# Rows of a routed expert layer added to the output by a scattering transfer per block, and a sixth weight buffer for the layer before

## The diff under test

In layer 1 the residual rows R1 are stored to the output as soon as the first block's load is issued. A table of two words per slot (the token's row, and its gate) is scattered to DRAM and loaded back, one column pair per block. For each block VectorE adds the bias, multiplies by the gates into a tile of its own, and GpSimd issues an indirect transfer that adds these rows to the output in DRAM; empty slots have a row number out of bounds. The store of each block's result, the ten gathers, the last pass over R1 and the stores behind it are gone. GpSimd issues an expert's weight loads behind the adding scatter of the last block of the expert two before it. In layer 0 a sixth weight buffer is made of two free regions, the graph weights are loaded at expert 8 and not at 12, the degrees are counted behind experts 12 and 13, and the residual addition of y goes from GpSimd to ScalarE, behind the router. Some semaphores are merged; that part is cut here.

```diff
@@ -101,7 +101,8 @@
         if e + 2 < E0:
             g += [("einT", e + 2, i) for i in range(2)]
         g += [("hT", e)] + [("eo", e, i) for i in range(2)]
-    g += [("deg",)]
+        if e == E0 - 4:
+            g += [("deg",)]
...
@@ -371,15 +372,20 @@
         hT = RTt[:, 2688:3072].rearrange("p (c n) -> p c n", c=F0C)
         oE = [RTt[:, 3072 + 768 * i:3840 + 768 * i] for i in range(2)]
         EW = [CTt[:, 6250:10858], wk(0, 4608), wk(6500, 4608), wk(11108, 4608), R2t[:, 0:4608]]
-        wiE = [w[:, 0:2304].rearrange("p (k n) -> p k n", k=KD) for w in EW]
-        woE = [w[:, 2304:4608].rearrange("p (c n) -> p c n", c=F0C) for w in EW]
+        wiE = [w.rearrange("p (k n) -> p k n", k=KD) for w in [w[:, 0:2304] for w in EW] + [RTt[:, 4608:6912]]]
+        woE = [w.rearrange("p (c n) -> p c n", c=F0C) for w in [w[:, 2304:4608] for w in EW] + [R2t[:, 4608:6912]]]
+        buffers0 = [0, 1, 2, 3, 4, 5, 1, 2, 3, 4, 5, 1, 2, 3, 5, 1]
+        assert len(buffers0) == E0
 
         def place0(e):
-
-            return 1 + (e - 1) % 4 if e else 0
+            return buffers0[e]
 
         def loads0(e):
-            return 32 * ((e - 1) // 4 + 1 if e else 1)
+            return 32 * buffers0[:e + 1].count(buffers0[e])
+
+        def user0(e):
+
+            return max((n for n in range(e) if buffers0[n] == buffers0[e]), default=None)
 
...
@@ -418,8 +424,15 @@
         first1 = wk(9560, 9)
         first_i = WK[:, 9570:9579].bitcast(I32)
         slot1 = WK[:, 9580:9590].bitcast(I32)
-        tick = wk(9592, 1)
-        gath1 = [R2[0:TP, t, :] for t in range(T)]
+        tick = wk(9592, 4)
+        gated = wk(10000, 768)
+        meta = wk(10800, 20, "p (t two) -> p t two", t=T)
+        meta_i = WK[:, 10800:10820].bitcast(I32).rearrange("p (t two) -> p t two", t=T)
+        token_i = WK[:, 10820:10830].bitcast(I32)
+        block_meta = wk(10832, 2 * (MAXB + 1))
+        block_meta_i = WK[:, 10832:10832 + 2 * (MAXB + 1)].bitcast(I32)
+        token_b = WK[:, 10870:10871].bitcast(I32)
+        no_token = wk(10880, 2 * (MAXB + 1))
...
             weights_of(4)
+            weights_of(5)
             for e in range(0, E0, 2):
                 after("eo", e, 1)
                 if e + 4 < E0:
                     tokens_of(e + 4)
-                for n in (e + 4, e + 5):
-                    if 4 < n < E0:
+                for n in range(E0):
+                    if user0(n) in (e, e + 1):
                         weights_of(n)
-                if e == 12:
+                if e == 8:
                     load(gW_in, kchunks(Wg1), "in_gW")
...
+            sp.wait_ge(sem("zeros_set"), 2)
+            load(scr_meta1.rearrange("(p r) two -> p (r two)", p=128), no_token, "slots_zeroed")
             sp.wait_ge(sem("scattered1"), 16 * T)
             load(xb, scr_in1[0:BLK, :], "in_xb")
+            sp.wait_ge(sem("m1_rows"), T)
+            for t in range(T):
+                sp.dma_start(out[t * TP:(t + 1) * TP, :], R1[0:TP, t, :]).then_inc(sem("out_stored"), 16)
+            sp.wait_ge(sem("scattered2"), 16 * (T - 1))
+            sp.wait_ge(sem("block_stored"), 16)
+            with nc.allow_non_contiguous_dma(reason="two words per slot"):
+                load(block_meta.rearrange("p (b two) -> p b two", two=2), scr_meta1.rearrange("(b p) two -> p b two", p=BLK), "in_meta")
             blocks = sp.value_load(first_i[0:1, E1:E1 + 1], min_val=E1, max_val=MAXB)
             with sp.Fori(1, blocks + 1) as b:
                 sp.wait_ge(sem("block_turned"), b)
                 sp.dma_start(xb, scr_in1[bass.ds(b * BLK, BLK), :]).then_inc(sem("in_xb"), 16)
-            for t in range(T):
-                sp.wait_ge(sem("out_rows"), t + 1)
-                sp.dma_start(out[t * TP:(t + 1) * TP, :], R1[0:TP, t, :]).then_inc(sem("out_stored"), 16)
-            sp.wait_ge(sem("out_stored"), 16 * T)
...
@@ -938,6 +957,16 @@
             mm(ps[0:TP, 0:160], upto[0:TP, 0:TP], oh, True, True)
             close(mm(ps[0:TP, 160:320], ones[0:TP, 0:TP], oh, True, True))
 
+            def degrees():
+                pe.wait_ge(sem("counts_split"), T)
+                pe.wait_ge(sem("consts"), 5)
+                ps = group("deg")
+                for t in range(T):
+                    for j in range(T):
+                        for a in range(2):
+                            ins = mm(ps[0:TP, t:t + 1], CT2[a][0:TP, j, t * TP:(t + 1) * TP], one16[0:TP, 0:1], j + a == 0, j + a == T)
+                close(ins)
+
...
@@ -971,15 +1000,8 @@
                         for d in range(2):
                             ins = mm(ps[half(d), 0:HALF], hT[:, c, half(d)], woE[place0(e + d)][:, c, i * HALF:(i + 1) * HALF], c == 0, c == F0C - 1)
                     close(ins)
-
-            pe.wait_ge(sem("counts_split"), T)
-            pe.wait_ge(sem("big_set"), 2)
-            ps = group("deg")
-            for t in range(T):
-                for j in range(T):
-                    for a in range(2):
-                        ins = mm(ps[0:TP, t:t + 1], CT2[a][0:TP, j, t * TP:(t + 1) * TP], one16[0:TP, 0:1], j + a == 0, j + a == T)
-            close(ins)
+                if e == E0 - 4:
+                    degrees()
...
                 if t < T:
                     do(A(R2[0:TP, t, :], R1[0:TP, t, :], ACT.Identity, bias=y_shift[0:TP, t:t + 1], scale=rstd[0][0:TP, t:t + 1]), sem("y_rows"))
@@ -1284,6 +1306,9 @@
                     turned_tile("m0", t - 2)
             act.wait_ge(sem("shifted"), 1)
             do(A(G2[0:TP, :, :], G0[0:TP, :, :], ACT.Exp), sem("gate_exps"))
+            for t in range(T):
+                do(A(R1[0:TP, t, :], R1[0:TP, t, :], ACT.Identity, bias=y_shift[0:TP, t:t + 1], scale=gate0[0:TP, t:t + 1]), sem("y_added"))
+
...
-            act.wait_ge(sem("deg_copied"), 1)
-            do(A(dinv[0:TP, :], dinv[0:TP, :], ACT.Sqrt), sem("deg_root"))
             act.wait_ge(sem("in_gW"), 16)
+            filled(act, "eo", E0 - 4, 1)
             for k in range(KD):
                 do(A(gW[0][:, k, :], gW_in[:, k, :], ACT.Copy), sem("gW_high"))
+            emptied(act, "deg")
+            do(A(dinv[0:TP, :], dinv[0:TP, :], ACT.Sqrt), sem("deg_root"))
             act.wait_ge(sem("gW_split"), KD)
...
@@ -1376,9 +1402,6 @@
                     act.wait_ge(sem("block_turned"), b + 2)
                     block_T()
 
-                    act.wait_ge(sem("block_out_emptied"), b + 2)
-                    act.dma_start(scr_out1[bass.ds(b * BLK, BLK), :], oB).then_inc(sem("block_stored"), 16)
-
...
@@ -1507,12 +1530,9 @@
                 sums(q)
             all_emptied(pool, "agg2", T - 1, 1)
             split_pieces("router")
-            for t in range(T):
-                pool.wait_ge(sem("y_rows"), t + 1)
-                do(g.tensor_tensor(R1[0:TP, t, :], R1[0:TP, t, :], R2[0:TP, t, :], ALU.add), sem("y_added"))
...
             do(g.memset(tick, 0.0))
             do.settle()
             split_pieces("wg")
@@ -1546,22 +1568,29 @@
             for t in range(T):
                 g.indirect_dma_start(scr_in1, bass.IndirectOffsetOnAxis(ap=slot1[0:TP, t:t + 1], axis=0), R2[0:TP, t, :], None,
                                      bounds_check=MAXB * BLK - 1, oob_is_err=False).then_inc(sem("scattered1"), 16)
-            for e in range(2, E1):
-
-                done = pool.value_load(first_i[0:1, e - 1:e], min_val=e - 1, max_val=MAXB)
-                pool.wait_ge(sem("block_out"), done)
-
-                do(g.tensor_tensor(tick, tick, tick, ALU.add))
-                do.settle()
-                pool.dma_start(w1E[e % 2], kchunks(F1w[e])).then_inc(sem(f"in_fe{e % 2}"), 16)
-                pool.dma_start(w2E[e % 2], kchunks(F2w[e])).then_inc(sem(f"in_fe{e % 2}"), 16)
+            pool.wait_ge(sem("slots1"), 2)
+            pool.wait_ge(sem("slots_zeroed"), 48)
+            for t in range(T):
+                g.indirect_dma_start(scr_meta1, bass.IndirectOffsetOnAxis(ap=slot1[0:TP, t:t + 1], axis=0), meta[0:TP, t, :], None,
+                                     bounds_check=MAXB * BLK - 1, oob_is_err=False).then_inc(sem("scattered2" if t + 1 < T else "block_stored"), 16)
+            do(g.tensor_tensor(tick[:, 1:2], tick[:, 0:1], tick[:, 0:1], ALU.add), sem("ticks"))
+            do.settle()
+            pool.wait_ge(sem("out_stored"), 16 * T)
+            pool.wait_ge(sem("blocks_known"), 1)
+            for e in range(E1):
+                b0 = pool.value_load(first_i[0:1, e:e + 1], min_val=e, max_val=MAXB - 1)
+                b1_ = pool.value_load(first_i[0:1, e + 1:e + 2], min_val=e + 1, max_val=MAXB)
+                with pool.Fori(b0, b1_) as b:
+                    pool.wait_ge(sem("block_rows"), b + 2)
+                    g.tensor_tensor(tick[:, 1:2], tick[:, 0:1], tick[:, 0:1], ALU.add).then_inc(sem("ticks"), 1)
+                    g.indirect_dma_start(out, bass.IndirectOffsetOnAxis(ap=token_b, axis=0), gated, None,
```

(106 more changed lines are left out.)

## The program it belongs to

```python
# layer 0: 16 experts, at most 64 tokens each; y = layernorm(x), normed = rmsnorm(y) * ln_w
h = relu(einsum('becd,edf->becf', expert_in, wi))        # wi: 16 x 768 x 384
expert_out = einsum('becf,efd->becd', h, wo)             # wo: 16 x 384 x 768
x = x + y + router_prob * where(routed, combined, normed)
...
# layer 1: 8 experts, no limit on tokens; each token goes to the expert of its largest logit
gate = max(softmax(x @ Wg)); expert_idx = argmax(...)
h = silu(x @ W1[e] + b1[e])                              # W1: 8 x 768 x 384
out = x + gate * (h @ W2[e] + b2[e])                     # e = expert_idx of the row
```

## The kernel as it stood

| | |
|---|---|
| time, median of 3 | 2477.42 us (2477.33 to 2477.48) |
| the profiled execution | 2477.52 us, span 2475.8 us |
| TensorE / VectorE / ScalarE / GpSimd busy | 80% / 55% / 31% / 32% of the span |
| first expert layer (experts 0 to 15) | 1614 to 1725 us of the span |
| second expert layer, its blocks | 2276 to 2423 us |
| from the last block to the end | 2423 to 2475.8 us |
| mean granted TensorE clock | 0.9 |

### One profiled run, no edit

The page is one execution under the profiler, slowest core; times in us unless marked ns, Lnnn a source line. Parts: engine busy times, 40 slices in busy tenths (PEclk is TensorE's granted clock), DMA queues, the critical chain, the costliest instruction groups (busy, mean ns, idle before and its releaser), DMA issues.

```text
span 2475.8 us, 36703 instructions
## 1 busy us (share of the span) xinstructions
PE 1983.8 (80%) x13300; PEld 1520.2 (61%) x13300; DVE 1369.0 (55%) x2732; ACT 776.2 (31%) x1601; POOL 788.4 (32%) x719
## 2 busy tenths in 40 slices
PE   4968988899778988988976497577789999793991
PEld 3735655566557677677665476533678888683770
DVE  5487566766597577577277664712683124651111
ACT  2442222201565465364254443210330001220110
POOL 4550002100575366365343243410123401401002
PEclk9989999999889999999988799588799999885995
DMA  6210000021600000000100131278311200024554
GB/s 190 81 45 20 14 14 20 11 81 51 242 14 7 26 14 14 26 14 14 32 1 1 61 79 57 66 305 323 66 33 58 64 1 1 1 82 128 204 191 137
DMA packets 84320, 172.68 MB, mean 70 GB/s; under 512 B 20049, under 2 KB 50161, under 8 KB 80075
## 3 DMA queue, kind: packets, MB, share of 16 engines
q1 hardware_dynamic: 69211, 131.88, 15.8%
q0 software_dynamic: 12800, 32.85, 4.4%
q10 hardware_dynamic: 2160, 5.90, 0.6%
HBM read 134.61 MB, written 37.38 MB: 69 GB/s over the span
## 4 chain that ended last, share of the span: by engine, by line
PE 55%; DVE 23%; DMA 6%; issue 5%; ACT 5%; POOL 2%; SPq 2%; DVEq 1%; POOLq 0%; ACTq 0%
PE bank L636 13%; PE bank L638 13%; PE bank L637 13%; PE bank L632 9%; PE bank L721 3%; DVE WK L1624 3%; DVE WK L1811 3%; DVE WK L1817 2%; DVE R1t L1835 2%; DVE WK L1839 2%; DMA WK<-in_L_ffn_wo_dram 2%; DMA R1t<-scr_xm 2%; ACT WK L1217 2%; PE bank L665 2%; ACT WK L1209 2%
## 5 line engine op out<-in xcount | busy, mean ns | idle before, releaser
L1479 POOL TENSOR_TENSOR WK<-WK 125x250 f32<-125x250 f32 x225 | 167.6, 745 | 272.4 <-DVE WK L1817 258.5
L636 PE MATMUL bank<-WK 125*128 125x250 f16 x800 | 229.9, 287 | 9.1 <-issue 9.1
L637 PE MATMUL bank<-WK 125*128 125x250 f16 x800 | 228.1, 285 | 0.0
L638 PE MATMUL bank<-WK 125*128 125x250 f16 x800 | 227.3, 284 | 0.0
L1482 POOL TENSOR_TENSOR WK<-WK 125x1250 f16<-125x1250 f32 x50 | 143.1, 2863 | 67.4 <-ACT WK L1192 67.4
L1705 DVE TENSOR_SCALAR CTt<-CTt 125x125 f16 x416 | 124.7, 300 | 67.4 <-issue 36.7
L1706 DVE TENSOR_SCALAR R1t<-CTt,MISC 125x500 f16 x416 | 151.3, 364 | 0.0
L1811 DVE SCALAR_TENSOR_TENSOR WK<-WK,MISC 125x1250 f32<-125x1250 f32 x50 | 111.4, 2227 | 52.8 <-ACT WK L1209 52.8
L636 PE MATMUL bank<-CTt,RTt 128*125 128x384 f16 x360 | 120.4, 334 | 23.4 <-DVE RTt L1622 23.4
L721 PE MATMUL bank<-R1t,CTt 125*125 x416 | 106.3, 394 | 32.5 <-DVE R1t L1706 24.9
L1217 ACT ACTIVATE WK<-WK,MISC 125x250 f32<-125x250 f32 x250 | 103.9, 491 | 81.3 <-DVE WK L1811 81.3
(11 more groups left out here) (369 smaller groups left out, 5629.0 us busy)
## 6 DMA issues: line engine op xcount, KB each, us to landing
CTt<-in_L_ffn_W_dram POOLq DMA_DIRECT2D x16, 1152.0 KB, 10.0
WK<-in_L_ffn_wi_dram SPq DMA_DIRECT2D x12, 1152.0 KB, 10.9
WK<-in_L_ffn_wo_dram SPq DMA_DIRECT2D x12, 1152.0 KB, 13.8
R1t<-in_L_gnn_W_dram SPq DMA_DIRECT2D x64, 128.0 KB, 2.3
WK<-in_L_mix_W_qkv_dram SPq DMA_DIRECT2D x18, 384.0 KB, 3.7
scr_in<-CTt SPq DMA_DIRECT2D x1, 6912.0 KB, 29.2
WK<-in_L_mix_w_qkv_dram SPq DMA_DIRECT2D x18, 384.0 KB, 3.1
CTt<-in_L_gnn_W_dram SPq DMA_DIRECT2D x4, 1536.0 KB, 10.5
```

The source lines that it names most:

```text
L636: nc.tensor.matmul(o, lhsT[0], rhs[0], start=first, stop=False)
L637: nc.tensor.matmul(o, lhsT[0], rhs[1], start=False, stop=False)
L638: return nc.tensor.matmul(o, lhsT[1], rhs[0], start=False, stop=last)
L1479: do(g.tensor_tensor(S, U[0:TP, 0, :] if t == 1 else S, U[0:TP, t, :], ALU.add), sem("P_sums") if t == t0 + HT - 1 else None)
```

## On the chip

The edit saved 0.58% of the run time.

| | before | after |
|---|---|---|
| time, median (4 runs each here) | 2477.45 us | 2463.58 us (2460.62 to 2466.38) |
| ratio | | 0.9942, 95% interval 0.9928 to 0.9955 |
| profiled span | 2475.8 us | 2464.4 us |

A forecast was written before the change was run, and what follows sets the result against it. The prediction took the kernel's end to be bound by transfers, with 52.7 us behind the last block. Its terms, -44 + 24 + 15 - 15 = -20 us, gave 2457 us, range 2430 to 2486.

The forecast's parts named there:

- The end of the kernel: Behind layer 1's last block: one multiplication, one issue and one adding scatter, estimated 9 us, replace 52.7 us, removing 44 us.
- The first block: Between layer 1's first and second block: residual-row stores of about 30 us delay the second block's load, 24 us lost.
- The weights in the blocks: Layer 1 loop: weights issued some 3 us later share the queue with adding scatters, 15 us lost.
- The first expert layer: Layer 0: final addition bound by the gathers at about 1739 us, 13 us gained, plus 2 from the moved addition.
- hiding the count of degrees: Layer 0: the last wait for weights, 14.9 us, should hide the 19.1 us count; final addition 13 us earlier.
- the addition taken off GpSimd: Residual addition of y, moved off GpSimd: 2 us gained.
- the waits for weights stay: First expert layer: waits for weights remain, since all bytes still pass; the last one is 14.9 us.
- The rival: Layer 1 blocks: an adding scatter of 14 us or more against a period of about 9 us, about 2532 us; slower 0.12.

## Looking back

### Why the prediction was right, and where its terms were off

The forecast was faster, by 20 us, to 2457 us. The kernel became faster by 13.9 us, from 2477.45 to 2463.58 us, ratio 0.9942 (0.9928 to 0.9955). The main cause of the outcome is in the second expert layer: the end behind the last block shrank from 53.2 to 11.6 us, and 30.6 of these 41.6 us were given back inside the blocks, 22.8 of them in one wait for the second block behind the early stores. With the change to the first expert layer alone the kernel took 2473.6 us, ratio 0.9976, which leaves 8.4 us to the second.

**The end of the kernel.** The forecast was that one multiplication, one issue and one adding scatter of 9 us stay where 52.7 us stood, 44 us removed. Measured: 11.6 us stay, 41.6 us removed. The mechanism held; the stretch was 2.6 us longer than estimated, with 5.4 us of it from the issue's start to the next instruction that waited for the landing (2455.4 to 2460.8 us) and 3.6 us from there to the end.

**The first block.** The forecast was that 3.84 MB of residual rows, put on the blocks' queue at about 121 GB/s, hold the second block back and cost 24 us. Measured: a wait of 22.8 us. With the stores moved to a stretch near 2000 us, where the DMA engines had almost nothing to do (one attention part left out of the stored rows) the wait was gone and the kernel took 2441.4 us, ratio 0.9845 (0.9826 to 0.9864). Moved only ahead of the scatter to the blocks, the stores also removed the wait, but the scatter then landed 44.6 us after its first issue and not 26.5 us, and the kernel took 2454.3 us: there the stores delayed another transfer on the critical path.

**Why the stores are slow.** The forecast took their rate from the trace and did not ask where it came from. It comes from the 125 rows of a tile: with each store cut into 112 and 13 rows, in the same place, the share of the DMA engines rose from 0.32 to 0.99 and the rate from 130 to 378 GB/s in windows of 5 us, the wait fell from 22.8 to 6.3 us, and the kernel took 2445.4 us, ratio 0.9859 (0.9839 to 0.9878). The Trainium skill, page DMA: Bandwidth & Descriptors, section "Why a DMA increments its semaphore by 16 and not by 1", says that a transfer is spread over the largest number of engines up to 16 that divides the outermost dimension of both its sides. By that rule 125 rows use 5 engines, which is by estimate a share of 0.31, and 112 rows use 16; the traces agree, with 0.32 and 0.99.

**The weights in the blocks.** The forecast was 15 us lost to weights that are issued later and share the queue with the adding scatters, part of it 2 to 3 us for each of several experts. The 10.6 us that it read as a wait for such a load were the load's time in flight; TensorE stood still for 3.1 us of them. Only this load was waited for again, 8.6 us: it was issued 3.2 us later against TensorE's work, as forecast, and took 2.3 us longer. All that the blocks lost beside the first wait is 7.8 us, so this term was put at twice what it cost. With these loads issued by ScalarE, on its own queue and as soon as TensorE had ended the last block that used the buffer, the wait was 0.7 us and the kernel took 2454.7 us, ratio 0.9911 (0.9894 to 0.9927). The later issue and the software queue were changed together in that run, so their shares are open; that the adding scatters take the DMA engines from the loads does not explain the wait, since they still ran beside a load that now came in time.

**The first expert layer.** This step failed. The forecast was 15 us: 13 by hiding the count of degrees, 19.1 us of TensorE, in the last wait for weights, read as 14.9 us, and 2 from the addition taken off GpSimd. The 14.9 us were the last load's time in flight. TensorE worked during more than half of it and stood still for 6.4 us, as its timeline of the kernel before shows in brackets:

```profile
1713.14 5.41 PE L632 MATMUL bank<-WK,RTt 128*64 128x384 f32 x24 [6.40 <-DMA WK<-in_L_ffn_wo_dram]
```

A count of 19.1 us could not hide there, and the sixth buffer of the same change made the gap smaller still: with the count put back behind the experts, TensorE waited 2.3 us for the last weights. So nearly all of the count, 17.8 us in the changed kernel, lay on the path. The last pair's result left TensorE 120.4 us after the first tokens with the count moved, 103.1 us after them with the count put back, and 110.1 us in the kernel before. The gathers behind it gave the first addition at 1747.0 us, not at 1739. With the first layer's part alone the kernel gained 5.9 us, ratio 0.9976 (0.9963 to 0.9988), and in its trace none of it lies between the first tokens and the first gathered rows (137.8 us, 137.9 before).

The forecast that the waits for weights stay failed too. The sixth buffer ended them (19.6 us before, none after), but the tokens of the next pair are loaded on the same queue behind those weights, and TensorE waited 9.9 us for tokens instead.

With the count put back, the stretch from the first tokens to the first addition was 8.7 us shorter in the trace (127.8 us for 136.5), yet the kernel's time did not move: 2463.4 us, ratio 0.9945 (0.9928 to 0.9961), where a gain of 8.7 us would be a ratio near 0.991. Whether this is worth any time stays open.

The addition taken off GpSimd was worth more than forecast: the stretch in which the tiles of y are made took 25.9 us before and 21.5 to 21.7 us in all seven kernels that have the addition on ScalarE, so 4.2 us or more and not 2. Executions with the same code begin this stretch anywhere from 1538.0 to 1545.1 us, which is why smaller parts of the 3.9 us gained ahead of the experts cannot be told from variation.

**What would have made it slower.** The rival was an adding scatter of 14 us or more, above a block's 9.1 us. All transfers of this kind in the changed kernel, by the view of the output's tile:

```profile
L1586 POOL DMA_INDIRECT out_dram<-WK x15: 1542/1583/1722, 2315.9 to 2455.4; - x15
...
  DVE WK L2234: 0.9, 1
...
DMA to landing us min/median/max: 3.9/5.6/8.2
```

They land in 3.9 to 8.2 us, below the period of a block, and VectorE waited 0.9 us for them in all.

**How the sum came out near.** Forecast -44, +24, +15, -15. In the pair of traces: -41.6 at the end, +22.8 for the second block, +7.8 in the rest of the blocks, -0.4 for all that comes ahead of them (the 5.3 us of the first layer less 4.9 us lost up to the first block, of which 2.5 us are the first block's load, 5.6 us to landing beside the stores and the table's scatters and 3.1 before, and 1.5 us the scatter to blocks, 26.5 us for 25.0). The cost of the weights was put 7 us too high, and the gain ahead of the blocks 15 us too high; the two errors partly cancel, which is luck. The sum of the traces is -11.4 us, and the medians differ by 13.9 us.

### What to carry to other kernels

When a store leaves the end of a kernel, ask which transfer is next in the queue it moves to, and how many DMA engines the store itself uses; a cut of 125 rows into 112 and 13 was worth 21 us here by the ratios, and an earlier place in the queue 10. A further buffer ends a wait only if what the engine needs besides is not behind the loads that the buffer lets start early. And work put into a wait has to be held against the time that the engine stands still, as it is after the change: a row of a load in the chain of waits gives its time in flight (14.9 us here), the brackets of the engine's timeline its wait (6.4 us).

### What the runs showed of the hardware

- An adding scatter of 128 rows (0.39 MB) to DRAM landed in 5.6 us in the median (3.9 to 8.2) after its issue, and an issue took 1.58 us of GpSimd. The plain scatters of 125 rows ahead of the blocks, ten in a row, landed in 7.5 us in the median.
- The same 3.84 MB went out at 130 GB/s in pieces of 125 rows and at 378 GB/s in pieces of 112 and 13, each read in a window of 5 us (2281 to 2286 us).
- VectorE's product on a tile of 125 x 768 floats took 2.34 us in the median of ten while GpSimd added tiles, and 1.01 us with that addition taken away.
- Two loads of 1.15 MB, issued just behind an adding scatter, took 1.47 and 1.39 us to issue, and 0.85 and 0.75 us in the kernel before, where they did not follow one.
